# Macaron transformer block: a new order of work where one local layer meets the next

## What was changed

The same instructions are issued in another order, at two places. On TensorE the variance product of half 1 stands ahead of the next layer's first queries and keys, and up product 3 between the queries and keys of block 0 and those of block 1. ScalarE squares the centred half 1 and loads its table before it rounds the next layer's input, takes the norm of half 1 next, runs GELUs 3 and 4 ahead of the copy of the turned queries, and moves the norms of block 1 behind GELU 5 and the table load. VectorE scales half 1 ahead of the rotary steps of block 0, and its gated product 3 stands ahead of the copy of the keys. In every layer VectorE takes the maxima of block 6 before it shifts half 0.

```diff
--- before.py
+++ after.py
@@ -530,12 +530,12 @@
                         up(0)
                 centred(1)
                 down(0)
+                variance(1)
                 if later is not None:
                     later[0](0)
-                variance(1)
+                up(3)
                 if later is not None:
                     later[0](1)
-                up(3)
                 up(4)
                 if later is not None:
                     later[2](0)
@@ -788,8 +788,8 @@
                     t = n % HT
                     fn(gel[:, n % 2, :], psum[:, GATE[n], :], ACT.Gelu, bias=vec[l][:, 3 + t:4 + t]).then_inc(gelu_done, 1)
 
-                def squares(n):
-                    for i in range(2):
+                def squares(n, which=(0, 1)):
+                    for i in which:
                         act.wait_ge((q_done, k_done)[i], n0 + n + 1)
                         act.wait_ge((ssq_done, ssk_done)[i], n0 + n)
                         fn(sq[:, i, :], psum[:, i, :], ACT.Square).then_inc((sqq_done, sqk_done)[i], 1)
@@ -857,22 +857,25 @@
                         centred_squares(0)
                 gelu(1)
                 gelu(2)
+                centred_squares(1)
+                nc.scalar.preload_act_table_set(LN_EXP)
                 if later is not None:
                     later[0](0)
                     later[0](1)
-                centred_squares(1)
+                deviations(1)
+                if later is not None:
+                    later[1](0, (0, 1))
+                    later[1](1, (0,))
+                    later[2](0)
+                    later[1](1, (1,))
+                gelu(3)
+                gelu(4)
+                if later is not None:
+                    later[3](0)
+                gelu(5)
                 nc.scalar.preload_act_table_set(LN_EXP)
                 if later is not None:
-                    later[1](0)
-                deviations(1)
-                if later is not None:
-                    later[2](0)
-                    later[1](1)
-                    later[3](0)
                     later[2](1)
-                for n in range(3, 6):
-                    gelu(n)
-                nc.scalar.preload_act_table_set(LN_EXP)
 
             def ffn(s, ph):
                 lay, ln = s * (2 * LAYERS) + ph * LAYERS, s * LNS + (1 if ph == 0 else 3 + LAYERS)
@@ -1106,6 +1109,8 @@
                     if c < NB:
                         maxima(c, 0)
                         maxima(c, 1)
+                    if c == NB - 2:
+                        shifted(0)
                     if c == NB - 1:
                         scaled(0)
                     if c + 2 < NB:
@@ -1129,7 +1134,6 @@
                         added(0)
                     if c == 5:
                         added_odd(0)
-                        shifted(0)
                 gated(0)
                 added(1)
                 added_odd(1)
@@ -1140,17 +1144,17 @@
                 if later is not None:
                     later[0](0)
                     later[0](1)
-                    for i in range(2):
-                        later[1](0, i)
-                        later[2](0, i)
                 scaled(1)
                 if later is not None:
-                    for i in range(2):
-                        later[1](1, i)
-                        later[2](1, i)
+                    for n in range(2):
+                        for i in range(2):
+                            later[1](n, i)
+                            later[2](n, i)
+                gated(3)
+                if later is not None:
                     later[5](0)
-                for n in range(3, 6):
-                    gated(n)
+                gated(4)
+                gated(5)
                 if later is None:
                     mlp_added(1)
```

## The computation

```python
x = x + 0.5 * ffn(layernorm(x))
x = x + attn(layernorm(x))
x = x + 0.5 * ffn(layernorm(x))

def local_layer(x):                    # 2 layers in each ffn
    h = shift_token(x)                 # half of the channels come from the token before
    q, k, v = split(h @ wqkv)          # 8 heads of 64
    q, k = rotary_xpos(l2norm(q) * qs, l2norm(k) * ks)
    x = x + local_attention(q, k, v) @ wo      # windows of 64, the window before is seen too
    h = layernorm(shift_token(x)) * lg + lb
    a, g = split(h @ w1 + b1)          # 2 x 341
    return x + (a * gelu(g)) @ w2 + b2
```

## Baseline

| quantity | value |
|---|---|
| median of 3 runs | 3240.56 us (3238.87 to 3246.44) |
| profiled execution, its own time | 3247.24 us |
| its span in the profile | 3245.4 us |
| TensorE matmul busy | 2839.1 us (87%) |
| VectorE busy | 2055.9 us (63%) |
| ScalarE busy | 2007.8 us (62%) |
| GpSimd busy | 1227.3 us (38%) |
| mean granted TensorE clock | 0.945 of full speed |
| chain that ended last | PE 67%, DVE 13%, ACT 12%, issue 6%, POOL 1% |

### Its profile

One profiled execution on the slowest core, in us unless ns is written; L12 is line 12 of the kernel. 1 busy time (PEld: TensorE's weight loads), 2 busy tenths in 40 slices (PEclk: granted clock), 3 DMA queues, 4 the chain that ended last, 5 costly groups with the idle time before them and its releaser, 6 DMA issues.

```text
span 3245.4 us, 58689 instructions
## 1 busy us (share of the span) xinstructions
PE 2839.1 (87%) x19136; PEld 1678.1 (52%) x19136; DVE 2055.9 (63%) x4307; ACT 2007.8 (62%) x5037; POOL 1227.3 (38%) x1228
## 2 busy tenths in 40 slices
PE   6896999889888799988988879998898887999888
PEld 4563444456555344455655534445565553444555
DVE  7665666567666566656676556665567655665666
ACT  5664666567666466666766646666566664665666
POOL 3331454433332245542342225455234312455422
PEclk9997999899899799999999989998899998999899
DMA  3000111000100011000000001100000000110000
GB/s 106 1 1 19 36 34 33 2 1 2 31 1 1 19 35 34 33 2 1 2 31 1 1 19 35 41 26 2 1 1 31 1 1 20 49 34 19 1 1 8
DMA packets 41277, 58.28 MB, mean 18 GB/s; under 512 B 9168, under 2 KB 30288, under 8 KB 40784
## 3 DMA queue, kind: packets, MB, share of 16 engines
q1 hardware_dynamic: 41040, 55.21, 5.5%
HBM read 53.09 MB, written 2.10 MB: 17 GB/s over the span
## 4 chain that ended last, share of the span: by engine, by line
PE 67%; DVE 13%; ACT 12%; issue 6%; POOL 1%; SPq 0%; DVEq 0%; DMA 0%; ACTq 0%; POOLq 0%
PE psum L632 7%; PE psum L611 6%; PE psum L583 5%; ACT psum L816 5%; PE psum L441 4%; PE psum L613 4%; PE psum L408 4%; PE psum L561 3%; PE psum L482 3%; DVE lsq L1207 3%; PE psum L423 3%; PE psum L492 3%; PE psum L483 3%; PE psum L355 3%; PE psum L381 3%
## 5 line engine op out<-in xcount | busy, mean ns | idle before, releaser
L916 ACT ACTIVATE aprobs<-psum,acol 128x512 f32<-128x512 f32 (+3 forms) x768 | 405.7, 577 | 378.8 <-PE psum L616 289.1
L270 POOL TENSOR_TENSOR rot<-rot,tsin 128x512 f32<-128x512 f32 x256 | 328.0, 1282 | 645.5 <-DVE tsin L1024 645.5
L1207 DVE CUSTOM_DVE_ANT_0 lsq<-psum,arow 128x512 f32<-128x512 f32 (+3 forms) x768 | 397.1, 554 | 274.2 <-PE psum L587 148.8
L310 POOL TENSOR_TENSOR acc<-acc,aprobs 128x512 f32<-128x512 f32 (+3 forms) x512 | 449.7, 901 | 284.2 <-ACT aprobs L916 283.6
L816 ACT ACTIVATE psum<-psum,negm 128x128 f32<-128x128 f32 x1024 | 355.6, 360 | 82.1 <-DVE negm L1035 81.4
L279 POOL TENSOR_TENSOR rot<-rot,rn 128x512 f32<-128x512 f32 x256 | 268.0, 1068 | 250.0 <-ACT rn L801 249.5
L632 PE MATMUL psum<-aprobs,v 128*64 128x512 f32 (+3 forms) x1536 | 332.8, 512 | 0.0
L611 PE MATMUL psum<-aqq,akk 128*128 128x512 f32 (+3 forms) x768 | 321.2, 419 | 4.0 <-ACT aqm L897 4.0
L441 PE MATMUL psum<-pt,vw 64*128 64x128 f32 x2048 | 282.9, 284 | 22.0 <-ACT pt L821 22.0
L441 PEld LDWEIGHTS psum<-pt,vw 64*128 64x128 f32 x2048 | 245.6, 188 | 65.5 <-issue 40.1
L613 PE MATMUL psum<-aqm,akl 96*128 96x512 f32 (+3 forms) x768 | 270.4, 352 | 0.0
(11 more groups left out here) (132 smaller groups left out, 6293.1 us busy)
## 6 DMA issues: line engine op xcount, KB each, us to landing
arow<-a_rows SPq DMA_DIRECT2D x64, 512.0 KB, 4.8
awq<-a_proj SPq DMA_DIRECT2D x64, 64.5 KB, 1.9
xn<-xt SPq DMA_DIRECT2D x5, 512.0 KB, 3.3
tab<-tables SPq DMA_DIRECT2D x2, 1024.0 KB, 8.6
awv<-a_val SPq DMA_DIRECT2D x32, 64.0 KB, 3.9
abv<-a_bv SPq DMA_DIRECT2D x32, 64.0 KB, 3.9
awo<-a_out SPq DMA_DIRECT2D x32, 64.0 KB, 1.8
out<-x SPq DMA_DIRECT2D x4, 512.0 KB, 2.8
```

The lines of the kernel that those rows point to most:

```text
L270: nc.gpsimd.tensor_tensor(r, r, tsin[:, i, :], ALU.add).then_inc((addq_done, addk_done)[i], 1)
L310: nc.gpsimd.tensor_tensor(to, to, new, ALU.add).then_inc(acc_done[j], 1)
L916: fn(aprobs[:, c % 3, j, 0:qn], psum[:, 4 + j, 0:qn], ACT.Exp, bias=acol[:, q, j, kb:kb + 1], scale=D ** -0.5).then_inc(ap_done[j], 1)
L1207: last = nc.vector.tensor_tensor_reduce(junk[:, j, 0:kn], psum[:, 2 + j, 0:kn], arow[:, j, k:k + kn], 1.0, -3e38, ALU.add, ALU.max, accum_ ...
```

## On the chip

Change in run time: -2.4%.

The changed kernel takes 3159.49 us (median of 5 runs, 3158.68 to 3163.44), the kernel before 3240.56 us: a ratio of 0.9755 with a 95% interval of 0.974 to 0.9769. That is 81 us less; the forecast was 43 us less, with 3184 us as the lower end of its range.

What follows compares the result with a forecast made beforehand. No engine was taken as full; the order of work within each engine sets the time. From 3240.6 us, 34 us at eight seams and 10 us in block 6 gave 3197 us; predicted 3198 us, range 3184 to 3222.

Steps and rivals of the forecast that it cites:

- The seam's new order: Seam from layer 0 to layer 1: norm and up products of half 1 come earlier, next layer's exponentials start 4.2 us earlier.
- One seam read for eight: Layer seam, once in each of 8 local passes: the first seam's gain counted for all eight, about 34 us.
- The amount of work is unchanged: At the seams: the change only reorders work and leaves its amount the same; no time was set for this.
- Block 6: Each of 16 local layers: maxima move up about 1.2 us, weighted values on TensorE leave 0.6 us each, 10 us.
- The other side: Seam: block 1's late norms delay its turned queries, up products slow the head; loses 1 us net, 3250 us; slower 0.02.

## Review

### Why the prediction was right on the side and wrong in the size

The forecast was 3198 us, from 34 us at the seams and 10 us in block 6; the kernel took 3159.49 us. The main cause of the measured outcome is the new order of work at the seams: by the traces it gives 40 us. TensorE's clock gives 20 us there and 6.6 us in the feed-forward stretches ahead of the seams, and block 6 gives 19 us. That makes 85 of the 88.5 us by which the two profiled spans differ. (The profiled execution of before was 6.7 us above its median, so the medians differ by less, 81 us, and how much of the 6.6 us they hold is open.)

**The seam's new order, right.** The forecast was that the exponentials of the next layer start 4.2 us earlier, because the last up product and the last GELU come earlier. With the old order kept and the clock held at 1.00 by filler matmuls, a seam of the first local pass takes 26.44 us from GELU 2 to the next layer's exponentials; in the changed order it takes 22.33 (22.58 in the very first): 4.1 us. Over 8 seams that is 215.0 against 178.6 us, and 3.7 us more in the blocks right behind them. The steps came as forecast as well: counted from GELU 2, the first up product of half 1 starts after 8.66 us (forecast 8.6) and the last after 17.22 (forecast 17.3). That 4.2 meets 4.1 is in part chance: the forecast was worked out from the first seam with its lower clock in it, and there the exponentials come 27.29 - 22.58 = 4.7 us earlier. The gain needs both parts of the interleaving: with up product 3 put back behind the next queries and keys the kernel took 3182.87 us, with the GELUs put back behind the head 3183.05 us, about 23 us more than the change in each case. The norm of half 1 ahead of the head, without the interleaving, took 3226.07 us.

**One seam read for eight, wrong.** The sum took the 4.2 us of the first seam times eight, 34 us; the order gave 40, 3.7 of them right behind the seams. The seams of the second pass took 30.3 us where the first took 27.3. Part of that is an instruction that the first seam does not show to be at risk: the scaled half's bias add on VectorE. All 32 of these adds in the kernel before, and in the changed one (duration: min/median/max ns):

```profile
L1076 DVE TENSOR_SCALAR h<-h,vec x32: 485/486/1365, 114.9 to 3229.7; 128x512 f32<-128x512 f32 x32
```

```profile
L1079 DVE TENSOR_SCALAR h<-h,vec x32: 485/486/488, 113.1 to 3139.5; 128x512 f32<-128x512 f32 x32
```

It takes 486 ns, and 1365 where GpSimd multiplies at the same time. From the timeline of the kernel before, second seam:

```profile
714.92 1.36 DVE L1076 TENSOR_SCALAR h<-h,vec 128x512 f32<-128x512 f32 x1
714.96 2.22 POOL L279 TENSOR_TENSOR rot<-rot,rn 128x512 f32<-128x512 f32 x2
```

The first up product of half 1 waited for it. With the clock held full by fillers these seams took 27.31 us against 26.44, the same 0.87 us. The change runs the scaling ahead of the rotary work that feeds GpSimd, and all 32 adds take 0.49 us. By "SBUF — State Buffer" of the Trainium skill (Who interferes with whom) a VectorE instruction in a mode with two ports, which a TENSOR_SCALAR can enter, and a GpSimd instruction take turns at one shared pair of ports: whichever issues first has it for its whole length, and the other stands still. The trace agrees in the taking of turns: GpSimd's first multiplication takes its usual 1.04 us and ends at 716.00, the add ends behind it at 716.28, and the second multiplication takes 1.22 us. It does not show who issued first, as the record of the add starts 0.04 us ahead.

**"The amount of work is unchanged", the step that failed most.** The forecast took TensorE's matmuls as equally long before and after; it had no term for the clock. The profiled seams of before ran at a mean clock of 0.83 to 0.94, each with one or two stretches at 1.2 GHz, about 62 us in sum by their mean clocks (27.29 us at 0.87 hold 7.1 us at half speed, and so on); after, none. The price is shown with the order kept: with filler matmuls in every wait of TensorE at the seam the kernel fell from 3244.51 to 3217.08 us. In its trace the seams and the stretches right behind them are 19.6 us shorter. The 6.6 us that bring the clock's share to 26 lie in the stretches between GELU 0 and GELU 2, where the profiled execution of before had about 13.7 us at 1.2 GHz and the changed kernel none. They are not shown to belong to the seam: with block 6 changed alone those dips were gone too, and with the fillers one of the two was still there.

The sign stood in the trace of before. In its first seam, behind a wait of 2.20 us:

```profile
133.68 0.79 PE L355 MATMUL psum<-wqkh,hh 128*128 128x512 f32 x1 [2.20 <-DVE hl L1011]
...
134.26 0.63 PE L356 MATMUL psum<-wqkl,hh 128*128 128x512 f32 x1
```

In the second seam the same two matmuls, behind the same wait but at full clock, take 0.49 and 0.39 us. "TensorE: Matmul & The Clock Gate" of the Trainium skill (Terms) gives the throttled time times the missing share of pulses as the penalty. By that the 76 us at half clock would be worth about 38 us, an estimate from the page; the measured 26 is less. Where TensorE has slack the lower clock costs nothing: with block 6 changed alone the first seam kept one such stretch, at the head (mean clock 0.94), and took 26.44 us, as long as at full clock with the fillers.

**Block 6, the mechanism right and the size off.** The forecast was that the maxima move up by 1.2 us and that TensorE's weighted values then hide half of it, 0.6 us for each layer. The maxima did move up by 1.17 us, and on TensorE the turned queries behind the weighted values by only 0.5 us, near the forecast. But the whole 1.16 us came through in the time of the layer: 302.2 us became 283.6 over 16 layers, 18.6 us in place of the 10 of the forecast, with block 6 changed alone as with the whole change. The chain ran through ScalarE: the exponentials of the second four heads start 3.07 us after the maxima in both kernels (106.72 against 103.65 before, 104.85 against 101.78 now), and the copy of the turned queries and the turned probabilities move with them. TensorE's weighted values were not what bounded the block: the path from the maxima through ScalarE was.

**The other side did not come.** The rival of the forecast was that block 1's norms, now last on ScalarE, would delay the turned queries of block 1 (3250 us). In the trace of the changed kernel they end near 147.9 and GpSimd has scaled these queries and keys by 150.08; TensorE turns the queries at 151.09, behind the values' products and their copy on ScalarE and not behind the norms.

### What to carry to other kernels

Where TensorE's matmuls alternate with waits (here 0.8 to 2.6 us long), look at the granted clock of the stretch and at the duration of one matmul before and behind each wait before you price a reordering: an order that closes the waits can also shorten the matmuls. Price every occurrence of a seam, not the first times their number. When two moves feed each other (a product issued early, its consumer issued early), expect that each alone gives only a part.

### What the runs showed that was not expected

- Filling the waits at three places left dips in all eight seams (clock 0.88 to 0.94) and the time unchanged at 3240.4 us; filling every wait removed them all (1.00) and gave 27 us. The seams of the first of these two hold about 45 us at 1.2 GHz in place of 62 by their mean clocks, and are only 1.0 us shorter in sum: where a dip falls counts as much as how long it is.
- With block 6 changed alone the first seam shortened from 27.29 to 26.44 us although nothing in it was moved, as its clock went from 0.87 to 0.94. So a difference of about 1 us in a seam is no evidence for a change of order until the clocks are compared.
- A bias add on VectorE of 128x512 took 1365 ns in place of 486 beside a GpSimd multiplication, and in the old order that made four of the eight seams 0.87 us longer at full clock.
- What stays open: whether the lower clock that remains between the sequences and in the attention could be avoided in the same way was not tried. The changed kernel still has about 290 us at 1.2 GHz by its mean clock of 0.954, none of it in the seams. The new order at the seams was not run without the change in block 6 either.
